# Two feed-forward halves around causal attention on eight cores: first query loads issued by ScalarE, and four score chunks kept instead of three

## The chip, the cores and the metric

The kernel runs on all 8 cores of one Trainium2 chip. Four cores share one batch row; each of them computes the whole attention of its row and its own 32 of the 128 columns of the last step, and no core waits for another. A time is the device time of the slowest core in microseconds. In the profile PE is the matrix engine (its weight loads apart, as PEld), DVE the vector engine, ACT the scalar engine, POOL the engine called GpSimd, and SP the engine that issues most of the transfers.

## What is computed

The reference is a residual sandwich over x of shape (2, 1024, 128):

```
x = x + 0.5 * ffn(layernorm(x))      # 127 routed tokens of 1024: small attention, then a 512-wide gelu layer
x = x + attention(layernorm(x))      # 16 heads of 8 columns, rotary embedding, causal softmax over 1024 tokens
x = x + 0.5 * ffn(layernorm(x))
```

The change lies in the middle step. With q and k after the rotary embedding, it is

```
scores = einsum('bhqd,bhkd->bhqk', q, k) / sqrt(8)
attn = softmax(where(causal, scores, -inf), axis=-1)
out = einsum('bhqk,bhkd->bhqd', attn, v)
```

## The kernel before

**The middle step, from projection to scores.** The 1024 tokens are worked on in two halves of 512. For each half PE projects queries and keys, and DVE and POOL add the rotary terms. Each result, in float32, is then split into three bf16 parts (high, middle, low) that together hold it: ACT rounds the high part (`high`), the difference goes on (`remainder`), ACT rounds the middle part (`middle`), and the rest is the low part (`low`, by POOL for queries and by DVE for keys). All parts lie in one buffer, `parts_cmp`. SP stores every part to a scratch tensor in memory, `qk_parts` (`store_part`, line 417: one transfer for each half, each of queries and keys, and each part). From there the parts come back stacked, three times three of them on 72 partitions, so that one bf16 product sums all nine products of parts: `load_keys` (line 389) and `load_queries` (line 396), three transfers of each for a unit.

**Units, tiles and chunks.** A unit is one group of four heads for one half of the queries, in the order of `UNITS`: two of the first half, four of the second (long, over all keys), two of the first. Each unit goes through two passes. The first finds the maxima: PE makes 16 score tiles of 128 queries (`score_tile`), four tile banks being in turn, and DVE takes the maximum of each (`tile_max`, line 861). POOL splits the maxima into three bf16 parts, PE turns them (`turn_max`), ACT copies them out (line 1039), and SP writes them under the queries as three more rows (line 433). The second pass makes the scores again, turned, with the maximum already taken off (`score_chunk`), in chunks of up to 512 queries; ACT takes the exponential (`exps`, line 1028) into one of the kept buffers of `p_buf`, POOL zeroes what lies behind the diagonal (line 586), and PE multiplies by the values in pieces of 256 (`values`, line 1384). When a unit's pieces are summed, ACT copies the sum out (line 1045), PE turns it (line 1398) and DVE divides by the row sums (`normalise`, line 872).

**What sets the order.** Each engine runs its own program in order and waits on semaphores. The order of the attention is written out by hand, as one letter a step, in `STEPS`: `t` a tile, `s` a part of a score chunk, `p` a piece of the value product, `m` and `x` the maxima's turning and splitting, `k` the zeroing, `z` the turning of a finished unit, `w` a filler product that keeps PE busy. All engines walk the same list and take their own steps from it. `BANKS` gives the score bank of every `s`, `m` and `z`. `CHUNKS_KEPT` says how many chunks of exponentials are kept: ACT waits before chunk e until the values of chunk e - 3 are done (line 1027).

**The queues around the change.** SP stores the first half's six parts, waits for all six to land (line 426), loads units 0 and 1, stores the second half's six parts, waits, loads unit 2, and then goes on unit by unit. ACT runs `high`, `middle` for the first half, then for the second, then copies V out of PSUM in two halves (`values`, line 1006). PE waits for both copies of V (line 1415) before it walks `STEPS`, and in the first tile for the unit's keys and queries (lines 1320 and 1321).

## Time and profile before

| | |
|---|---|
| median of 3 runs (lowest to highest) | 242.55 us (241.96 to 243.52) |
| the profiled execution's own time | 242.1 us |
| its span, slowest of 8 cores (core 6) | 240.4 us (238.2 to 240.4) |
| PE busy, of the span | 215.7 us, 90% |
| DVE busy | 177.6 us, 74% |
| ACT busy | 128.3 us, 53% |
| POOL busy | 68.5 us, 28% |
| longest wait of PE put down to a transfer (queries, line 396) | 3.9 us, once |

The time is the span and what lies around it, 1.7 us in this execution. Busy shares are means over stages that have different limits, so the table only says which engines come into question. A busy PE is one that has products in flight, not one at its full rate. The stretch from the first score tile to the attention's last product is about half of the span; what is said of it is read from windows and timelines.

### The profile page before, as it was taken

What the parts mean: (1) busy time and instruction counts of PE and PEld (TensorE: products, weight loads), DVE (VectorE), ACT (ScalarE), POOL (GpSimd) and SP (SyncE); (2) the same over time, 40 slices, a digit from 0 to 9 for tenths busy, and PEclk for the clock granted to TensorE, in tenths of its full rate; (3) what the DMA queues carried; (4) which work ended last, traced back from release to release, by engine and by line L of the source; (5) the groups of instructions that cost most, each with busy time, mean ns of one, the idle gap of its engine ahead of it and who ended that gap; (6) DMA issues with size and microseconds to landing.
All of it is one profiled execution on the core that took longest, in us unless ns stands there. A gap on an engine that the chain in (4) does not pass through costs nothing.

```text
span 240.4 us, 4993 instructions; the slowest of 8 cores (238.2 to 240.4 us)
## 1 busy us (share of the span) xinstructions
PE 215.7 (90%) x1775; PEld 117.7 (49%) x1784; DVE 177.6 (74%) x599; ACT 128.3 (53%) x303; POOL 68.5 (28%) x135
## 2 busy tenths in 40 slices
PE   6666999798876999999999999999999999789985
PEld 2326967563342433433344445445545565377672
DVE  6997687474865999999897787897840078886943
ACT  3630377313450044728867776875879953205931
POOL 4883280023572114140041023023115351005000
PEclk9995899999996799999999999999999999999999
DMA  3984000000236431305001001000000000000000
GB/s 98 267 189 156 0 3 3 0 0 0 87 128 188 135 123 55 98 1 151 1 3 51 3 1 52 3 0 5 0 5 3 3 1 3 0 0 3 1 3 22
DMA packets 6774, 11.08 MB, mean 46 GB/s; under 512 B 2172, under 2 KB 4572, under 8 KB 6493
## 3 DMA queue, kind: packets, MB, share of 16 engines
q1 hardware_dynamic: 6749, 10.76, 15.5%
q8 instruction: 14, 0.23, 0.4%
q14 instruction: 11, 0.09, 0.1%
HBM read 8.86 MB, written 1.70 MB: 44 GB/s over the span
## 4 chain that ended last, share of the span: by engine, by line
PE 41%; issue 7%; DVE 5%; POOL 2%; POOLq 0%; ACT 0%; DVEq 0%
PE psum L1068 26%; PE psum L1384 12%; PE psum L1398 1%; POOL rstd L514 1%; DVE stats L626 1%; DVE slots_t L675 1%; POOL shared L530 1%; DVE xa L882 1%; DVE parts_cmp L655 1%; PE psum L1404 0%; POOL base L536 0%; DVE slots_t L679 0%; DVE mv L630 0%; POOL base L537 0%; PE psum L1082 0%
## 5 line engine op out<-in xcount | busy, mean ns | idle before, releaser
L861 DVE CUSTOM_DVE_ANT_0 hidden<-psum,diagmask 128x128 bf16<-128x128 f32 (+7 forms) x128 | 89.0, 754 | 16.0 <-PE psum L1068 13.9
L1028 ACT ACTIVATE shared<-psum 128x512 f32<-128x512 f32 x144 | 74.9, 607 | 26.6 <-PE psum L1068 26.1
L1068 PE MATMUL psum<-k,q 72*128 72x512 bf16 (+1 forms) x192 | 50.4, 340 | 5.2 <-DMA q<-qk_parts 3.9
L1068 PE MATMUL psum<-q,k 75*128 75x512 bf16 (+2 forms) x192 | 45.5, 327 | 0.1
L1384 PE MATMUL psum<-shared,v 128*32 128x256 f32 (+1 forms) x640 | 37.8, 363 | 0.2 <-ACT rope_c L1045 0.2
L1068 PE MATMUL psum<-ones 128*128 128x512 bf16 x114 | 33.9, 410 | 2.4 <-DVE ones L789 2.1
L1068 PEld LDWEIGHTS psum<-k,q 72*128 72x128 bf16 x192 | 15.6, 100 | 29.8 <-DVE mx L861 15.2
L586 POOL TENSOR_SCALAR_AFFINE_SELECT shared<-shared 128x512 f32<-128x512 f32 x32 | 19.8, 635 | 31.0 <-ACT shared L1028 30.8
L1068 PEld LDWEIGHTS psum<-q,k 75*128 75x128 bf16 x192 | 16.4, 97 | 18.5 <-ACT shared L1028 6.3
L1384 PEld LDWEIGHTS psum<-shared,v 128*32 128x32 f32 x640 | 16.9, 109 | 16.1 <-issue 6.7
L597 POOL CAST max_of<-mx 128x16 bf16<-128x16 f32 x8 | 1.6, 196 | 63.1 <-DVE mx L861 54.9
L1068 PEld LDWEIGHTS psum<-ones 128*128 128x128 bf16 x122 | 11.9, 105 | 12.5 <-issue 3.8
L655 DVE SCALAR_TENSOR_TENSOR parts_cmp<-psum,xn,later 128x512 bf16<-128x512 f32 (+7 forms) x16 | 12.0, 811 | 0.7 <-PE psum L1082 0.7
L949 ACT ACTIVATE shared<-shared,nmx 128x127 f32<-128x127 f32 x32 | 12.3, 386 | 0.1
L521 POOL TENSOR_TENSOR rs<-ms,neghalf 128x1 f32<-128x1 f32 x4 | 2.3, 564 | 32.0 <-DVE ms L661 32.0
L908 ACT ACTIVATE xn<-xa,nmr,rstd 128x128 f32<-128x128 f32 x16 | 6.5, 482 | 8.4 <-POOL nmr L516 8.4
L514 POOL TENSOR_TENSOR rstd<-veps,neghalf 128x4 f32<-128x4 f32 x6 | 6.3, 1048 | 16.2 <-DVE veps L634 16.2
L861 DVE DVE_READ_ACCUMULATOR2_ANT mx<- 128x1 f32 x128 | 10.6, 83 | 0.0
L1068 PE MATMUL psum<-xn,slots_t 128*128 128x141 f32 x32 | 6.3, 371 | 4.2 <-DVE slots_t L675 4.2
L928 ACT ACTIVATE ht<-psum,ln 128x128 f32<-128x128 f32 x2 | 0.7, 367 | 17.0 <-PE psum L1180 17.0
L1039 ACT ACTIVATE shift<-psum 48x128 bf16<-48x128 f32 x8 | 2.1, 268 | 13.5 <-PE psum L1068 13.4
L1068 PE MATMUL psum<-shared,wqk 128*128 128x512 f32 x16 | 7.4, 603 | 2.0 <-ACT shared L985 2.0
(200 smaller groups left out, 306.9 us busy)
## 6 DMA issues: line engine op xcount, KB each, us to landing
k<-qk_parts SPq DMA_DIRECT2D x24, 96.0 KB
q<-qk_parts SPq DMA_DIRECT2D x24, 96.0 KB
qk_parts<-parts_cmp SPq DMA_DIRECT2D x12, 128.0 KB, 2.1
masks<-in_masks SPq DMA_DIRECT2D x1, 1024.0 KB, 8.0
rope_c<-in_rope SPq DMA_DIRECT2D x1, 1024.0 KB
xa<-in_x SPq DMA_DIRECT2D x2, 256.0 KB, 3.3
fw<-in_fw SPq DMA_DIRECT2D x2, 256.0 KB, 7.8
fwo<-in_fwo SPq DMA_DIRECT2D x1, 256.0 KB, 6.8
```

The lines of the kernel that those rows point to most:

```text
L514: P.tensor_tensor(half(rstd, h), half(veps, h), neghalf[:, 0:HB], ALU.pow).then_inc(rstd_ready, 1)
L530: P.tensor_tensor(ktm[:, hs], kt[:].unsqueeze(1).to_broadcast([128, HG, 128]), headmask[:, hs].unsqueeze(2).to_broadcast([128, HG, 128]), ...
L586: last = P.affine_select(out=v, in_=v, compare_op=ALU.is_ge, fill=0.0, base=0, pattern=[[0, HG], [1, 128]], channel_multiplier=-1)
L626: V.bn_stats(stats[:, k], x[:, k]).then_inc(vec_step, 1)
L655: V.scalar_tensor_tensor(cmp[:, CMP_AT[k]:CMP_AT[k + 1]], wrow[:, 128 * k:T], xn[:, k, AUX_W:AUX_W + 1], later[:, 0:T - 128 * k], ALU.is_l ...
L675: V.tensor_scalar(slots_t[:, k], iota_row[:], rcol[:, k:k + 1], None, ALU.is_equal).then_inc(slots_t_ready, 1)
L861: V.tensor_tensor_reduce(out=junk_v[:, x % 3, 0:n], in0=psum[:, first_bank:first_bank + (n + 511) // 512].rearrange("p a c -> p (a c)")[:, ...
L908: last = A.activation(xn[:, k, 0:D], x[:, k], ACT.Identity, bias=nmr[:, k:k + 1], scale=rstd[:, k:k + 1])
L949: last = A.activation(prob[:, h, 0:KEEP], sc[:, h, 0:KEEP], ACT.Exp, bias=nmx[:, h:h + 1], scale=-1.0, accum_out=prob_sum[:, h:h + 1])
L1028: A.activation(p_buf[:, e % CHUNKS_KEPT, n * m:n * m + n, 0:512 // n], bank(BANK_OF["st", e, m][0]).rearrange("p (j q) -> p j q", j=n), AC ...
L1068: return M.matmul(out, w, m, start=start, stop=stop)
L1384: last = M.matmul(psum[VW * j:VW * j + VW, OUTPUT_BANK, q:q + hi - lo], v_set[:, kb, HG * g + j], p_buf[:, e % CHUNKS_KEPT, j, lo:hi], sta ...
```

## The change

Three things change together.

1. The store of the first half's low queries, and the three loads of unit 0's queries, leave SP's program and are issued by ACT, in a new function `send_first_queries` between the first half's `middle` and the second half's `high`. Every store now has a semaphore of its own, so a load can wait for one part.
2. SP, with five stores left for the first half, waits for the three of the keys, loads unit 0's keys, then waits for the three of the queries and loads unit 1.
3. Four chunks are kept. The fourth buffer is laid over the first 4096 of `parts_cmp`'s 6144 columns, where the stored parts lie; ahead of the first exponential that goes there (chunk 3) ACT waits for the second half's six stores. `STEPS` and `BANKS` are written anew. The list has the same 144 `s`, 72 `p`, 128 `t`, 24 `k` and 8 each of `m`, `x` and `z`; it has 20 `w` where 23 stood.

```
-CHUNKS_KEPT = 3
+CHUNKS_KEPT = 4
...
 STEPS = (
-    "ststsppppssttststtstsppmxssssssppkmsssppskssszkpppskssszsppskssTksppssssspkJsspkpkpnppzz")
...
+    "tststtsppstststsppxppmsszssssspkppssskssspkpppskszszsssssskTspkpppsssskJpsksppkpnppzz")
...
-        p_buf = shared[:].rearrange("p (c j q) -> p c j q", c=3, j=HG)
+        p_buf = [a.rearrange("p (j q) -> p j q", j=HG)
+                 for a in (*(shared[:, HG * 512 * c:HG * 512 * (c + 1)] for c in range(3)), parts_cmp[:, 0:HG * 1024].bitcast(f32))]
...
-        stored_parts = [[sem(f"stored_parts{w}{h}") for h in range(2)] for w in range(2)]
+        stored_parts = [[[sem(f"stored_parts{w}{h}{p}") for p in range(PARTS)] for h in range(2)] for w in range(2)]
...
-            keys_sent = []
+            keys_sent = [(0, 0)]
...
-                             parts[:, which, p, cols]).then_inc(stored_parts[which][h], 16)
+                             parts[:, which, p, cols]).then_inc(stored_parts[which][h][p], 16)
...
             for h in range(2):
                 for p in range(PARTS):
                     for which in range(2):
-                        store_part(h, which, p)
-                for which in range(2):
-                    sp.wait_ge(stored_parts[which][h], 16 * PARTS)
-                for u in (range(FIRST_LONG), range(FIRST_LONG, AHEAD))[h]:
+                        if (h, which, p) != (0, 0, 2):
+                            store_part(h, which, p)
+                for p in range(PARTS):
+                    sp.wait_ge(stored_parts[1][h][p], 16)
+                if h == 0:
+                    load_keys(0, 0)
+                for p in range(PARTS):
+                    sp.wait_ge(stored_parts[0][h][p], 16)
+                for u in (range(1, FIRST_LONG), range(FIRST_LONG, AHEAD))[h]:
                     load_unit(u)
...
+            def send_first_queries():
+
+                ac.wait_ge(low_q_ready, 1)
+                ac.dma_start(qk_scr[0, 0, :, :, 2].rearrange("g d j t -> (g d) j t"),
+                             parts[:, 0, 2, 0:TH]).then_inc(stored_parts[0][0][2], 16)
+                for a in range(PARTS):
+                    ac.wait_ge(stored_parts[0][0][a], 16)
+                    src = qk_scr[0, 0, 0, :, a].rearrange("d j t -> d (j t)")
+                    ac.dma_start(q_set[HD * PARTS * a:HD * PARTS * (a + 1), 0, 0].rearrange("p j t -> p (j t)"),
+                                 src.unsqueeze(1).to_broadcast([HD, PARTS, HG * TH])).then_inc(queries_loaded[0], 16)
+
             high(0)
             tokens_turned(1)
             high(1)
             middle(0)
             middle(1)
+            send_first_queries()
             high(2)
             high(3)
             middle(2)
...
                 x = TAKEN_BEFORE["st", e, m]
                 ac.wait_ge(st_ps, x + 1)
+                if m == 0 and e == 3:
+                    for which in range(2):
+                        for p in range(PARTS):
+                            ac.wait_ge(stored_parts[which][1][p], 16)
                 if m == 0 and e >= CHUNKS_KEPT:
 
                     ac.wait_ge(prob_free, e - CHUNKS_KEPT + 1)
-                A.activation(p_buf[:, e % CHUNKS_KEPT, n * m:n * m + n, 0:512 // n], bank(BANK_OF["st", e, m][0]).rearrange("p (j q) -> p j q", j=n),
+                A.activation(p_buf[e % CHUNKS_KEPT][:, n * m:n * m + n, 0:512 // n], bank(BANK_OF["st", e, m][0]).rearrange("p (j q) -> p j q", j=n),
...
-                                            p_buf[:, e % CHUNKS_KEPT, j, lo:hi], start=(c == 0 and n == 0),
+                                            p_buf[e % CHUNKS_KEPT][:, j, lo:hi], start=(c == 0 and n == 0),
```

On SP, the first half's stores and what follows them before, with the semaphores that a row waits for (`stored_parts10` are the keys' stores of the first half, `stored_parts00` the queries'):

```order
L417 DMA qk_parts<-parts_cmp 32x4x512 [waits hi_ready] x2
L417 DMA qk_parts<-parts_cmp 32x4x512 [waits mid_ready] x2
L417 DMA qk_parts<-parts_cmp 32x4x512 [waits low_q_ready]
L417 DMA qk_parts<-parts_cmp 32x4x512 [waits low_k_ready]
L389 DMA k<-qk_parts 24x2048 [waits stored_parts10,stored_parts00]
L389 DMA k<-qk_parts 24x2048 x2
L396 DMA q<-qk_parts 24x1x2048 x3
L389 DMA k<-qk_parts 24x2048 x3
```

and the same place now (`stored_parts102` is the keys' low part of the first half):

```order
L418 DMA qk_parts<-parts_cmp 32x4x512 [waits hi_ready] x2
L418 DMA qk_parts<-parts_cmp 32x4x512 [waits mid_ready] x2
L418 DMA qk_parts<-parts_cmp 32x4x512 [waits low_k_ready]
L390 DMA k<-qk_parts 24x2048 [waits stored_parts102,stored_parts101,stored_parts100]
L390 DMA k<-qk_parts 24x2048 x2
L390 DMA k<-qk_parts 24x2048 [waits stored_parts002,stored_parts001,stored_parts000]
L390 DMA k<-qk_parts 24x2048 x2
L397 DMA q<-qk_parts 24x1x2048 x3
```

One store and three query loads are gone, and the first key load waits for the keys' stores alone.

On ACT, from the first half's middle parts to the copies of V, before:

```order
L1001 ACTIVATE parts_cmp<-shared 128x512 [waits rem_q_ready]
L1001 ACTIVATE parts_cmp<-shared 128x512 [waits rem_k_ready]
L995 ACTIVATE parts_cmp<-shared 128x512 [waits rot_q_ready]
L995 ACTIVATE parts_cmp<-shared 128x512 [waits rot_k_ready]
L1001 ACTIVATE parts_cmp<-shared 128x512 [waits rem_q_ready]
L1001 ACTIVATE parts_cmp<-shared 128x512 [waits rem_k_ready]
L1006 ACTIVATE v<-psum 128x64x8 [waits v_set_clear,v_ps] x2
```

and now:

```order
L1007 ACTIVATE parts_cmp<-shared 128x512 [waits rem_q_ready]
L1007 ACTIVATE parts_cmp<-shared 128x512 [waits rem_k_ready]
L1018 DMA qk_parts<-parts_cmp 32x4x512 [waits low_q_ready]
L1023 DMA q<-qk_parts 24x1x2048 [waits stored_parts000]
L1023 DMA q<-qk_parts 24x1x2048 [waits stored_parts001]
L1023 DMA q<-qk_parts 24x1x2048 [waits stored_parts002]
L1001 ACTIVATE parts_cmp<-shared 128x512 [waits rot_q_ready]
L1001 ACTIVATE parts_cmp<-shared 128x512 [waits rot_k_ready]
L1007 ACTIVATE parts_cmp<-shared 128x512 [waits rem_q_ready]
L1007 ACTIVATE parts_cmp<-shared 128x512 [waits rem_k_ready]
L1012 ACTIVATE v<-psum 128x64x8 [waits v_set_clear,v_ps] x2
```

Four transfers stand between the first half's middle parts and the second half's high parts, each behind a wait.

On PE, among the fourth unit's tiles (`k,q`), where the maxima of unit 2 are turned (`ident_bf,max_of`) and a finished unit is (`ident,rope_c`), before:

```order
L1068 MATMUL psum<-ident_bf,max_of 48x128
L1068 MATMUL psum<-q,k 128x256 x2
L1068 MATMUL psum<-k,q 128x512 x2
L1421 MATMUL psum<-ones,diagmask 128x512 x2
L1068 MATMUL psum<-k,q 128x512
L1068 MATMUL psum<-k,q 128x128
L1384 MATMUL psum<-shared,v 32x256 x4
L1068 MATMUL psum<-k,q 128x512
L1068 MATMUL psum<-k,q 128x256
L1398 MATMUL psum<-ident,rope_c 128x128 x4
```

and now:

```order
L1090 MATMUL psum<-ident_bf,max_of 48x128
L1090 MATMUL psum<-k,q 128x512 x2
L1406 MATMUL psum<-shared,v 32x256 x4
L1090 MATMUL psum<-k,q 128x512
L1090 MATMUL psum<-k,q 128x128
L1420 MATMUL psum<-ident,rope_c 128x128 x8
L1090 MATMUL psum<-k,q 128x512
L1090 MATMUL psum<-k,q 128x256
L1090 MATMUL psum<-q,k 128x512 x2
L1090 MATMUL psum<-k,q 128x512
```

The two fillers on line 1421 are gone, and two finished units are turned one behind the other where one was.

## Rows read from the trace of the kernel before

**Rows 1.** busy time by stretch of the slowest core: length, busy (instructions), clock, DMA

```profile
core 6: us, PE busy (x) PEld busy (x) DVE busy (x) ACT busy (x) POOL busy (x), PEclk, DMA share, GB/s
70.50:74.50 4.00, 0.06 (x2) 0.05 (x2) 0.89 (x1) 0.63 (x2) 3.09 (x2) 0.90 0.54 142
74.50:80.50 6.00, 6.00 (x20) 2.69 (x21) 5.08 (x23) 0.00 (x0) 0.00 (x0) 0.50 0.55 184
...
84.00:104.00 20.00, 19.08 (x143) 7.08 (x142) 19.66 (x56) 10.22 (x21) 5.14 (x11) 1.00 0.28 84
...
120.00:140.00 20.00, 19.93 (x192) 8.65 (x194) 16.46 (x35) 14.90 (x31) 3.31 (x8) 1.00 0.06 17
...
176.00:193.60 17.60, 17.54 (x201) 9.49 (x200) 3.39 (x16) 16.76 (x37) 6.34 (x13) 1.00 0.01 3
```

**Rows 2.** timeline of PE around the first tile: start, length, instruction, idle before

```profile
69.73 0.81 PE L1068 MATMUL psum<-ones 128*128 128x512 bf16 x3
74.48 0.80 PE L1068 MATMUL psum<-k,q 72*128 72x128 bf16 x3 [3.94 <-DMA q<-qk_parts]
```

**Rows 3.** timeline of SP, stores and loads: start and length of the issue

```profile
64.51 1.25 SPq L417 DMA_DIRECT2D qk_parts<-parts_cmp  x2
...
65.16 1.25 SPq L417 DMA_DIRECT2D qk_parts<-parts_cmp  x2
...
68.02 1.15 SPq L389 DMA_DIRECT2D k<-qk_parts  x3
69.21 2.19 SPq L396 DMA_DIRECT2D q<-qk_parts  x3
```

**Rows 4.** timeline of ACT, POOL and DVE over the first half's parts

```profile
67.08 1.32 ACT L995 ACTIVATE parts_cmp<-shared 128x512 bf16<-128x512 f32 x2 [3.27 <-POOL shared L556]
...
70.06 1.06 ACT L1006 ACTIVATE v<-psum 128x512 f32<-128x512 f32 x2
...
63.34 1.16 POOL L570 TENSOR_TENSOR parts_cmp<-shared,parts_cmp 128x512 bf16<-128x512 f32 x1 [0.74 <-ACT parts_cmp L1001]
...
63.92 1.12 DVE L834 TENSOR_TENSOR parts_cmp<-shared,parts_cmp 128x512 bf16<-128x512 f32 x1
```

**Rows 5.** issues of stores (L417) and of query loads (L396): nanoseconds, landing

```profile
L417 SPq DMA_DIRECT2D qk_parts<-parts_cmp x12: 528/601/1182, 61.2 to 78.0; - x12
...
DMA to landing us min/median/max: 2.1/2.1/3.1
...
L396 SPq DMA_DIRECT2D q<-qk_parts x24: 635/646/753, 69.2 to 147.4; - x24
```

**Rows 6.** DVE's tile maxima by width, 74.7 to 82.3: busy, mean ns, idle before

```profile
L861 DVE CUSTOM_DVE_ANT_0 hidden<-psum,diagmask 128x512 bf16<-128x512 f32 x4 | 2.8, 690 | 0.4 <-PE psum L1068 0.3
L861 DVE CUSTOM_DVE_ANT_0 hidden<-psum,diagmask 128x384 bf16<-128x384 f32 x4 | 2.2, 554 | 0.2 <-PE psum L1068 0.2
```

**Rows 7.** chain of waits from 104 us: start, length, group

```profile
107.24 0.38 PE psum L1421
...
109.24 0.44 PE psum L1398 x4
...
112.74 0.57 PE psum L1384 x8
...
120.52 1.00 PE psum L1384 x16
```

**Rows 8.** SP's stores of the second half, and ACT's first exponentials

```profile
75.45 3.17 SPq L417 DMA_DIRECT2D qk_parts<-parts_cmp  x5
...
87.56 5.02 ACT L1028 ACTIVATE shared<-psum 128x512 f32<-128x512 f32 x10 [3.37 <-PE psum L1068]
```

**Rows 9.** busy time by stretch of core 3 (columns as in the first group)

```profile
70.00:74.00 4.00, 2.06 (x8) 0.53 (x7) 1.12 (x6) 0.20 (x1) 2.62 (x1) 0.87 0.54 157
74.00:81.00 7.00, 6.94 (x28) 2.65 (x29) 6.67 (x33) 0.00 (x0) 0.38 (x2) 0.76 0.51 160
```

**Rows 10.** the page's costliest groups: ACT's exponentials

```profile
L1028 ACT ACTIVATE shared<-psum 128x512 f32<-128x512 f32 x144 | 74.9, 607 | 26.6 <-PE psum L1068 26.1
```

More of the change, by code:

```diff
@@ L125 @@
 STEPS = (
-    "ttttttwtwttwtwtwttwtwtwttwtwtwtxtwwwwmttttwtwtwttwtwtwsssttsstxssktstsspkmttkpttptpstsstsstpktssptstpkttppxtst"
-    "mstwwtkptzsstsssttsspststsstspppstsststsstspptsxststksstmppkppppststsstksstspstsstpptsstsstsppssttssstsppppxts"
-    "ststksstzmtksspppkpptsststssstsppststssstspptsststsstsppttstxsstkttststzmttpkppppsttttsssttksppttxstsstztsttst"
-    "ststsppppssttststtstsppmxssssssppkmsssppskssszkpppskssszsppskssTksppssssspkJsspkpkpnppzz")
+    "ttttttwtwttwtwtwttwtwtwttwtwtwtxtwtwwmtttwtwtwttwtwtwsstsststxstksstmpkptststpktsstpptsststsksstsptkstpktptptx"
+    "tmtptzztsstssstsstspststsstsspstsststsstppkppxpptmstsstsstspkpsktsststsstppptsststsstsppstsststsstsppppxpptmss"
+    "tstksstspkptsststksstsppptsststsstsppstsststsstsppppxpsttmtststttsksttstsppkptsttsstkztsttstsstpxpptmststtstts"
+    "tststtsppstststsppxppmsszssssspkppssskssspkpppskszszsssssskTspkpppsssskJpsksppkpnppzz")
 BANKS = (
-    "01201201201201201201201201021021021021021021021021021021021021021021021021021010210210210210210210210210212012"
-    "01201201201201201342013420134201304213204132041320")
+    "01201201201201201201201201201201201201201201201201201201201201201201201201201201201201201201201201201201201201"
+    "20120120120120123401234012340123401243012430124301")
 def attention_plan():
@@ L584, in hide_later @@
                 for at in diagonals(e):
-                    v = p_buf[:, e % CHUNKS_KEPT, :, at:at + 128]
+                    v = p_buf[e % CHUNKS_KEPT][:, :, at:at + 128]
                     last = P.affine_select(out=v, in_=v, compare_op=ALU.is_ge, fill=0.0, base=0,
```

## The prediction, made before the changed kernel was run

> **What bounds the kernel now.** I read the windows first, stage by stage. The change touches the stage from 61 us, where the first halves of the rotated queries and keys go out to memory, to 194 us, where the attention's last products end; the reader should see three regimes in it [rows 1]. From 70.5 to 74.5 no engine works much: PE is busy 0.06 of 4 us. From 84 to 104 DVE sets the pace, 19.66 of 20 us, with PE at 19.08. From 120 on PE does: 19.93 of 20 us, DVE 16.46; and from 176 to 193.6 it is 17.54 of 17.6, with ACT close behind at 16.76. So an idle stretch ahead of the first tile is paid in full: what follows is paced by DVE and then by PE, both in a fixed order, and starts when the first tile starts.
>
> Then the timeline around that stretch. PE's last filler ends at 69.73 + 0.81 = 70.54, and its first score tile starts at 74.48, after 3.94 us that end with a load of queries [rows 2]. What fills them stands on SP. Its last two stores, low queries and low keys, run from 65.16 to 66.41; their landing lets the key loads go at 68.02, and the query loads stand behind those from 69.21 to 71.40 [rows 3]. The last of the three starts near 71.40 - 0.65 = 70.75, so 3.7 us pass from the start of its issue to PE's start. ACT is not idle all that time, however: its two copies of V end at 70.06 + 1.06 = 71.12, and PE's program waits for both (line 1415) before any tile [rows 4]. That is the next wait in line.
>
> **The change, part by part.** *Issue moved to ACT.* The low queries are ready when POOL ends them, 63.34 + 1.16 = 64.50, the low keys when DVE does, 63.92 + 1.12 = 65.04 [rows 4]. ACT has been free since its middle parts and waits for the former. No row shows ACT issuing a transfer, so I take SP's prices: 0.60 us for a store (0.53 to 1.18), 0.65 for a query load (0.64 to 0.75), 2.1 us from a store to its landing (at most 3.1) [rows 5]. Then:
> - ACT: store 64.55 to 65.15; first two query loads, whose parts were stored long before, to 66.55; the third waits for the low part's landing, 64.55 + 2.1 = 66.65, and ends near 67.35. It lands by the 3.7 us above at 70.35.
> - SP: the middle keys' store begins at 64.51 and takes 0.6, the low keys go at 65.11 instead of 65.81, land at 67.2, and the three key loads (1.15 us together) run from 67.3 to 68.45. The last starts at 68.07; no row gives a key load's landing, so I bound it by the store's 2.1 and the query load's 3.7: 70.2 to 71.8.
> - What is queued behind ACT's waits: its next copy, the second half's high queries, starts at 67.08 now and then starts at 67.4. The V copies end 0.3 us later, at 71.4; the second half's stores come later on SP than these copies in either case, and do not feel it.
>
> So PE starts at 71.5 (V copies, 71.4, with the keys at 70.2 to 71.8), not at 74.48: **3.0 us less**. The ends: 2.1, where the low queries land after 3.1 us and ACT is held 1 us longer; 3.3, where ACT is held not at all and V ends at 71.12. The loads of later units and the second half's stores move forward on SP with the keys, so none of them becomes the next late thing.
>
> What the rule on shared hardware would make of this: SP's issue slices are all this trace has, no row shows two issuers at once. The Trainium skill, "Perfetto Trace Analysis", section "DMA Instruction — HWDGE (DVE, Sync)", says that one descriptor generator serves both sequencers and is locked by one at a time, the wait for it being part of the shown slice. By that rule the gain would be that of the third rival below, 1.8 us instead of 3.0.
>
> *The clock.* From 74.5 to 80.5 PE's granted clock is 0.50, the 1.2 GHz level, after PE had stood for 3.94 us; before it was 1.00 [rows 1, 2]. DVE stands in that stretch for want of tiles: 0.4 us ahead of the 512-wide ones and 0.2 ahead of the 384-wide ones [rows 6]. With PE idle for 1 us instead of 3.94 I expect the clock to stay at 2.4 GHz, and DVE, which paces this stage, to get the **0.6 us** back. The ends are 0 and 0.9, all that DVE stands there by the windows (6.00 - 5.08).
>
> *The order with four kept chunks.* The work is the same: 144 score parts, 72 pieces of the value product, 128 tiles. Counted in the two strings: 20 fillers instead of 23, of which two (line 1421, 0.38 us in its row) stood in PE's way at 107 us [rows 7]; and 28 runs of value pieces instead of 32, where a lone piece takes 0.57 us and the second of a pair only 1.00 - 0.57 = 0.43, so a run costs 0.14 to begin [rows 7]. That is 0.4 + 0.56, some 1 us, if PE alone set the pace. Until about 104 us DVE does, and the new order gives DVE the normalising of a unit's output earlier, between tiles. I take half, **0.5 us**; the ends are 0 and 1.5 (by the 65th tile the new order has also put one part, two pieces and a turn more behind it). The fourth buffer lies where the stored parts lay, and ACT waits there for the second half's stores: these are issued by 78.6 and land 2.1 later, before the first exponential at all, 87.56 [rows 8]. That wait costs nothing, even with all of it 3.5 us earlier.
>
> **The sum:** 242.1 - 3.0 - 0.6 - 0.5 = 238.0 against the profiled run's own 242.1. The median of the three runs shown is 242.55, 0.45 above it, and I carry that over: 238.4.
>
> **The rivals.** 1% is 2.4 us here, about what a measurement can tell from no change.
> - *The clock falls all the same* (0.20). On core 3 PE was busy for 2.06 of the 4 us ahead of the first tiles, idle for half as long as on core 6, and its clock still averaged 0.76 after [rows 9]. PE's first six tiles have no fillers between them. For it: that row. Against: the gap left is 1 us. Then 0.6 is lost: 239.0.
> - *Four chunks give the tail more than it saves* (0.10). After the last tile the new order leaves 21 value pieces and 5 turns, the old one 19 and 4: 2 x 0.43 + 0.44 = 1.3 us more for a PE that is full there [rows 1, 7]. It costs nothing if the last tile comes that much earlier. It costs it all where ACT, at 74.9 / 144 = 0.52 us an exponential, holds the stretch before it back [rows 10]. Then 242.1 - 3.0 - 0.6 + 1.3 = 239.8, or 240.2.
> - *The two issuers take turns* (0.10). Middle keys to 65.11, low queries to 65.71, low keys to 66.31, two query loads to 67.6, the third to 68.4, only then the keys, the last of them starting at 69.2 and landing by the 3.7 at 72.9; ACT is held until 68.4, V ends at 72.4. PE starts between 72.4 and 72.9, a gain of 1.8, and with 2 us of idle the clock falls: 242.1 - 1.8 - 0.5 = 239.8, or 240.25.
> - *ACT is the wrong place* (0.05), the one on the other side. The V copies stand behind ACT's four issues. If one costs ACT 1.6 us, ACT is released at 64.55 + 6.4 = 70.95, 3.9 later than now, and V ends at 75.0, after today's start: from there the change loses. At 2.2 us each, release is at 73.35, V ends at 77.4 and PE starts 2.9 late: 242.55 + 2.9 - 0.5 = 245. Against it: no issue of a store or query load on SP took over 1.18 us [rows 5].
>
> That the change does not do what it says is no case here: both tables and the issues are in the program's order as described.
>
> **Numbers.** My forecast, 238.4, has 0.55; its own range is 237.0 (ends of all three terms at their best, 242.1 - 3.3 - 0.9 - 1.5 = 236.4, with 0.45 carried 236.85) to 239.4 (start gain 2.1). The range for 8 in 10 takes in the second and the third rival on the high side and some run to run spread (241.96 to 243.52 before) on either: 236.6 to 240.8. Faster by over 1% is below 240.1: the forecast, the clock and a quarter of the two rivals that end just above that line, 0.55 + 0.20 + 0.05 = 0.80. The other three quarters are within 1%: 0.15. Slower: 0.05.
>
> **What would show it.** In the new profile: a load of queries issued by ACT three times between 65 and 67.5; the key loads on SP near 67.3 and before any query load there; PE's wait ahead of its first tile ending near 71.5 and put down to ACT's V copy or the keys, not to queries; a granted clock of 1.00 in the 6 us after that; DVE without idle in the first 16 tiles; no row of line 1421's filler; the attention's last product some 4 us earlier, near 189.5. It is wrong if ACT's issue slices are far longer than SP's, if PE's gap is still above 2 us, or if PE has new idle time between the 104th us and the end of the attention.

## The result, and the profile after

The changed kernel takes **240.13 us** (median of 20 runs, 239.27 at the lowest) against 242.51 for the kernel before (20 runs, 241.68 to 243.52): a ratio of 0.9909 with a 95% interval of 0.9895 to 0.9922, so 2.2 us or 0.9% faster. The forecast was 238.4 us, 4.1 less than before; a little over half of that came (the medians differ by 2.4, the ratio gives 2.2). Many executions ran with a lower clock on the cores of one die or both; all comparisons below leave these cores and runs out.

The profiled execution took 240.43 us, its slowest core (core 6 again) 238.7. Busy time by stretch of that core, columns as in [rows 1]:

```profile
core 6: us, PE busy (x) PEld busy (x) DVE busy (x) ACT busy (x) POOL busy (x), PEclk, DMA share, GB/s
70.50:74.50 4.00, 0.75 (x5) 0.31 (x4) 1.32 (x3) 1.80 (x4) 3.65 (x2) 0.93 0.70 141
74.50:80.50 6.00, 6.00 (x20) 2.59 (x19) 5.36 (x25) 0.00 (x0) 0.25 (x1) 0.50 0.59 182
84.00:104.00 20.00, 19.43 (x154) 7.68 (x154) 19.63 (x55) 11.40 (x23) 5.82 (x12) 1.00 0.28 78
120.00:140.00 20.00, 20.00 (x211) 8.91 (x203) 16.70 (x36) 13.69 (x28) 3.55 (x10) 1.00 0.06 17
176.00:193.60 17.60, 17.43 (x220) 10.43 (x213) 3.60 (x16) 16.29 (x34) 7.37 (x14) 1.00 0.01 3
```

Against [rows 1]: the empty stretch ahead of the first tile is nearly as empty (PE 0.75 of 4 us, it was 0.06), and the six microseconds after it still run at 0.50, the 1.2 GHz level. From 84 to 104 PE does more beside the same DVE, 19.43 of 20 us where it did 19.08. The transfer engines are busier in the empty stretch, 0.70 where they were 0.54.

PE around its first tile (start, length, instruction, idle before and what ended it), to be laid beside [rows 2]:

```profile
70.10 0.81 PE L1090 MATMUL psum<-ones 128*128 128x512 bf16 x3
74.16 1.55 PE L1090 MATMUL psum<-k,q 72*128 72x128 bf16 x6 [3.25 <-DMA k<-qk_parts]
```

The wait is 3.25 us instead of 3.94 and ends with a load of keys, where a load of queries ended it. SP's and ACT's timeline, answering to [rows 3] and [rows 4]:

```profile
61.56 4.90 SPq L418 DMA_DIRECT2D qk_parts<-parts_cmp  x5
69.06 2.49 SPq L390 DMA_DIRECT2D k<-qk_parts  x6
71.59 2.17 SPq L397 DMA_DIRECT2D q<-qk_parts  x3
...
64.89 0.64 ACTq L1018 DMA_DIRECT2D qk_parts<-parts_cmp  x1
65.57 2.63 ACTq L1023 DMA_DIRECT2D q<-qk_parts  x3
68.24 1.15 ACT L1001 ACTIVATE parts_cmp<-shared 128x512 bf16<-128x512 f32 x2 [4.06 <-POOL shared L562]
...
71.23 1.07 ACT L1012 ACTIVATE v<-psum 128x512 f32<-128x512 f32 x2
```

ACT sends unit 0's query loads from 65.57 to 68.20; SP sent them from 69.21 before [rows 3], so they go out 3.6 us sooner. But the key loads, forecast for 67.3, go at 69.06, later than the 68.02 of before. The chain of waits (start, length, what) says what they waited for:

```profile
64.94 0.60 SPq L418
65.59 3.38 DMA qk_parts<-parts_cmp
69.06 0.34 SPq L390
69.45 0.35 SPq L390
69.84 4.07 DMA k<-qk_parts
73.92 0.25 issue
74.16 6.89 PE psum L1090 x22
```

The low keys' store is issued at 65.59, lands 3.38 us later (its median was 2.1 before, [rows 5]), and the last of the three key loads lands 4.07 us after its issue. These two landings are the chain; no engine's work stands in it.

**Where the 2.4 us are.** The first tile is counted from SP's first store, since cores reach that store up to 2.5 us apart. The four stretches are worked out from the start times of SP's first store, of DVE's 1st, 17th and 49th tile maximum, and of the moments (means and variances) that DVE takes of the last feed-forward's second half. They are means over the 8 cores before, and over 16 cores (two profiled executions) after:

| stretch, us | before | after | difference | forecast |
|---|---|---|---|---|
| first store to 1st tile | 13.36 | 12.47 | -0.9 | -3.0 |
| 1st to 17th tile (low clock) | 7.38 | 7.53 | +0.15 | -0.6 |
| 17th to 49th tile | 22.40 | 22.47 | +0.1 | } -0.5 |
| 49th tile to last moments | 97.47 | 95.90 | -1.6 | } |

The sum is -2.2. The last stretch is the same on every core to 0.02 us, before and after.

### The profile page after: what moved, and what is told of

Its sections match the earlier page's. It is cut to its first block, busy times and chain, and to the rows that moved or that the text cites. A ratio compares the mean times of both kernels' runs of the same rounds, so it can differ in the third digit from the quotient of the medians.

```text
span 238.7 us, 4993 instructions; the slowest of 8 cores (236.4 to 238.7 us)
## 1 busy us (share of the span) xinstructions
PE 214.8 (90%) x1773; PEld 117.6 (49%) x1781; DVE 177.9 (75%) x599; ACT 128.2 (54%) x303; POOL 68.4 (29%) x135
## 4 chain that ended last, share of the span: by engine, by line
PE 58%; DVE 16%; issue 9%; DMA 6%; ACT 5%; POOL 4%; SPq 1%; POOLq 0%; DVEq 0%
PE psum L1090 40%; PE psum L1406 14%; DVE parts_cmp L661 4%; DVE hidden L867 3%; DMA rb<-in_rb 3%; ACT shared L955 2%; DVE slots_t L681 2%; DMA k<-qk_parts 2%; DMA qk_parts<-parts_cmp 1%; PE psum L1420 1%; DVE scr L646 1%; POOL rstd L520 1%; DVE stats L632 1%; ACT xn L914 1%; POOL shared L536 1%
## 5 line engine op out<-in xcount | busy, mean ns | idle before, releaser
L1050 ACT ACTIVATE shared<-psum 128x512 f32<-128x512 f32 x108 | 56.8, 607 | 12.0 <-PE psum L1090 11.5
L1090 PE MATMUL psum<-k,q 72*128 72x512 bf16 (+1 forms) x192 | 51.6, 341 | 4.2 <-DMA k<-qk_parts 3.3
L1090 PE MATMUL psum<-q,k 75*128 75x512 bf16 (+2 forms) x192 | 46.7, 327 | 0.3 <-DVE rope_c L880 0.3
L1406 PE MATMUL psum<-shared,v 128*32 128x256 f32 (+1 forms) x480 | 28.6, 362 | 0.2 <-ACT rope_c L1067 0.2
L592 POOL TENSOR_SCALAR_AFFINE_SELECT shared<-shared 128x512 f32<-128x512 f32 x24 | 14.9, 634 | 31.2 <-ACT shared L1050 30.2
L1050 ACT ACTIVATE parts_cmp<-psum 128x512 f32<-128x512 f32 x36 | 19.2, 602 | 2.8 <-PE psum L1090 2.6
L1406 PEld LDWEIGHTS psum<-shared,v 128*32 128x32 f32 x480 | 13.0, 109 | 11.7 <-issue 4.6
L1406 PE MATMUL psum<-parts_cmp,v 128*32 128x256 f32 (+1 forms) x160 | 10.3, 362 | 0.0
```

Source lines behind the costliest of these rows:

```text
L592: last = P.affine_select(out=v, in_=v, compare_op=ALU.is_ge, fill=0.0, base=0, pattern=[[0, HG], [1, 128]], channel_multiplier=-1)
L1050: A.activation(p_buf[e % CHUNKS_KEPT][:, n * m:n * m + n, 0:512 // n], bank(BANK_OF["st", e, m][0]).rearrange("p (j q) -> p j q", j=n), AC ...
L1090: return M.matmul(out, w, m, start=start, stop=stop)
L1406: last = M.matmul(psum[VW * j:VW * j + VW, OUTPUT_BANK, q:q + hi - lo], v_set[:, kb, HG * g + j], p_buf[e % CHUNKS_KEPT][:, j, lo:hi], sta ...
```

## The experiments

A time is the median of its runs, with their count; the span is the mean over the cores of all executions, with its standard error and their count; the three stretches are means over the cores of the profiled executions. The kernel before stood beside each of the three groups of runs, and its mean span was 239.46, 239.36 and 239.40 there.

| kernel | time (runs) | span (cores) | first store to 1st tile | 1st to 17th | 49th to moments |
|---|---|---|---|---|---|
| before | 242.51 (20) | 239.4 ± 0.1 | 13.36 | 7.38 | 97.47 |
| the change | 240.13 (20) | 236.77 ± 0.10 (156) | 12.74 | 7.58 | 95.90 |
| the change again | 239.68 (2) | 236.95 ± 0.16 (38) | 12.20 | 7.48 | 95.90 |
| issue alone | 241.98 (3) | 238.48 ± 0.12 (78) | 12.13 | 7.50 | 97.48 |
| order alone | 242.21 (1) | 238.13 ± 0.19 (30) | 13.57 | 7.58 | 95.90 |
| old lists, four chunks | none | 239.18 ± 0.26 (24) | 13.36 | 7.44 | 97.47 |
| before, no late fillers | none | 239.44 ± 0.23 (22) | | | |
| before, 12 fillers | 242.08 (5) | 238.85 ± 0.11 (87) | 13.66 | 7.03 | 97.47 |
| unit 1 later | 239.38 (1) | 236.94 ± 0.18 (46) | 12.02 | 7.59 | 95.90 |
| no query loads by ACT | 244.91 (4) | 238.14 ± 0.37 (54) | 10.53 | 6.74 | 95.90 |
| the same, rows of maxima first | none | 239.8 to 245.7 (4) | 10.33 | 6.58 | 95.90 |
| 12 fillers | 239.19 (1) | 236.23 ± 0.13 (40) | 12.44 | 6.65 | 95.90 |
| 12 fillers again | 238.51 (1) | 236.21 ± 0.16 (24) | 12.19 | 6.58 | 95.90 |
| unit 1 later, 12 fillers | 241.48 (6) | 237.35 ± 0.15 (92) | 12.38 | 7.01 | 95.90 |

**The two halves apart.** The issue alone: the kernel before with the store and the three loads moved to ACT and the order of SP's stores and loads as in the change, but three chunks and the old lists.

```diff
+            send_first_queries()
...
-                        store_part(h, which, p)
+                        if (h, which, p) != (0, 0, 2):
+                            store_part(h, which, p)
```

> The kernel before with the moved issue alone (ACT's store and query loads, keys ahead on SP); three chunks and the old order. Theory A (the trace of the change: the key loads land 4.1 us after the last issue, so the start gains little, and the rest of the gain is the order's): counted from the first store, PE's first tile comes 0.6 us earlier than before, the clock still falls, the time is 242.0 to 242.3. Rival B (the start is worth what was forecast and the new order eats it again): the first tile comes 2 to 3 us earlier and the time is 239 to 240.5.

The ratio is 0.9981 (0.9948 to 1.0014) and the span 1.0 lower. The first tile comes 1.2 us earlier, which lies between the two theories and nearer to A. Core 0, PE at its first tile and the stretch from there:

```profile
72.62 1.35 PE L1086 MATMUL psum<-k,q 72*128 72x128 bf16 x6 [2.39 <-DMA k<-qk_parts]
...
73.50:79.50 6.00, 5.94 (x19) 2.52 (x19) 5.24 (x27) 0.00 (x0) 0.64 (x1) 0.50 0.56 188
```

The issue brings 1.2 us at the first tile here and 0.6 and 1.2 in the two profiles of the whole change, and the granted clock is 0.50 after 2.39 us of waiting for keys, too.

The order alone: four chunks and the new lists, with the issue as before.

```diff
-CHUNKS_KEPT = 3
+CHUNKS_KEPT = 4
...
-    "mstwwtkptzsstsssttsspststsstspppstsststsstspptsxststksstmppkppppststsstksstspstsstpptsstsstsppssttssstsppppxts"
+    "tmtptzztsstssstsstspststsstsspstsststsstppkppxpptmstsstsstspkpsktsststsstppptsststsstsppstsststsstsppppxpptmss"
```

> The kernel before with four kept chunks and the new lists alone; every store and load on SP as before. Theory A: the stretch from the 49th tile to the end of the second half's projection is 1.6 us shorter, the start is as before, the time is 240.8 to 241.1. Rival B: the order is worth 0.5 us or costs something, 242.0 to 243.

The span is 1.3 lower and the last stretch takes exactly the change's 95.90, as theory A has it. The one run's time, 242.21, falls in the range of rival B, and one run can't tell the two apart; the span over 30 cores and the stretch, equal to 0.02 us on four cores, speak for A. The halves add up: -1.0 and -1.3 against -2.4 to -2.6 of the whole.

> The changed kernel again, on the same chip as the parts, so that parts and whole are compared side by side. If the parts add (issue alone -1.0 us of span, order alone -1.3), the whole has -2.3 of span against the kernel before and about 240.1 us; if they help or hinder each other, the whole differs from -2.3 by more than 0.4. The first tile comes 12.7 us after SP's first store (before: 13.4), the stretch from the 49th tile to the second half's moments takes 95.9 us (before: 97.5).

Its span, beside the parts, is 2.4 under the kernel before: neither half hides or helps the other. Its first tiles come at 12.20, nearer to the issue alone than the first profile of the change did.

**Which part of the order.** The fourth buffer with the old lists, and the old kernel without the two fillers of line 1421:

```diff
-CHUNKS_KEPT = 3
+CHUNKS_KEPT = 4
...
```

> The kernel before with the fourth kept buffer (laid over the stored parts, ACT's added wait included) and all six stores waited for one by one, but the old lists of steps and banks and the old issue of transfers. Theory lists: the order on PE is the list's, and ACT's wait for the values of chunk e - 3 was never what came last, so the buffer by itself gives nothing: 242.5 us and 97.5 us from the 49th tile to the second half's moments; the 1.6 us of the new order are the lists' alone (which need the fourth buffer). Rival buffer: ACT runs ahead of PE with one more chunk free and PE's waits for exponentials shrink: up to the 1.6 us of the new order, 95.9 us in that stretch.

```diff
-    "mstwwtkptzsstsssttsspststsstspppstsststsstspptsxststksstmppkppppststsstksstspstsstpptsstsstsppssttssstsppppxts"
+    "msttkptzsstsssttsspststsstspppstsststsstspptsxststksstmppkppppststsstksstspstsstpptsstsstsppssttssstsppppxts"
```

> The kernel before without the two fillers of line 1421 (among the fourth unit's tiles), nothing else. Theory path: they stand in PE's way and their 0.38 us come off the time: 242.1 us, the stretch from the 49th tile to the second half's moments 97.1 us instead of 97.5. Rival cover: DVE paces that stretch up to about 104 us and PE catches up behind it, so nothing comes off: 242.5 and 97.5.

The buffer alone gives nothing: 97.47 to 97.48 on each of the four cores, as before. So the gain needs the lists. The second kernel's span, 239.44 ± 0.23 against 239.40 ± 0.20 beside it, leans to "nothing comes off", but 0.38 lies within what the two errors leave open. Its profile, in which every core had a lower clock, leans the same way: five of its cores, at a mean granted clock of 0.86, take 111.14 to 111.15 us from the 49th tile to the moments, and the six cores at that clock in the two kernels with the fillers and the old lists (issue alone; old lists, four chunks) take 111.14 to 111.16. At that clock the two fillers cost nothing. What the lists do on PE can be read from the 17th tile to the last moments, where both kernels do the same tiles, parts and pieces. Core 6, before and then after (columns as in [rows 1]):

```profile
82.27:202.05 119.78, 117.66 (x1093) 54.61 (x1095) 92.14 (x273) 83.04 (x166) 27.65 (x66) 1.00 0.10 30
...
82.17:200.48 118.31, 116.38 (x1091) 54.49 (x1092) 92.83 (x272) 83.06 (x166) 27.63 (x66) 1.00 0.10 30
```

The stretch is 1.47 shorter; PE is busy 1.28 less and stands 0.19 less. The lists have three fillers and four runs of value pieces fewer there, and the prediction counted some 1 us of PE for two of the fillers and the runs. By the kernel without late fillers those two do not shorten the stretch, which leaves 0.56 of that count (the runs) against the 1.5 measured; what makes the rest is not shown.

**Why the start gains 0.9 to 1.2 and not 3.** Two candidates crowd the keys on the transfer engines: unit 1's loads, which SP sends right behind the keys, and ACT's query loads, which go out beside the low keys' store. First, unit 1's loads moved behind the second half's stores:

```diff
-                for p in range(PARTS):
-                    sp.wait_ge(stored_parts[1][h][p], 16)
                 if h == 0:
+                    for p in range(PARTS):
+                        sp.wait_ge(stored_parts[1][h][p], 16)
                     load_keys(0, 0)
-                for p in range(PARTS):
-                    sp.wait_ge(stored_parts[0][h][p], 16)
+
+            for h in range(2):
+                for which in range(2):
+                    for p in range(PARTS):
+                        sp.wait_ge(stored_parts[which][h][p], 16)
                 for u in (range(1, FIRST_LONG), range(FIRST_LONG, AHEAD))[h]:
```

> The change, with unit 1's key and query loads issued on SP behind the second half's stores instead of right behind unit 0's keys. Theory A1 (unit 0's keys are slowed by the loads issued right behind them): the keys land 1 us earlier, the first tile is 1 us earlier counted from the first store, and the time is 239.1, unless unit 1's own loads then come late for the 17th tile. Rival A2 (they are slowed by ACT's query loads ahead of them on the same DMA engines): the first tile stays where it is, the time is 240.1 or, with unit 1 late, up to 241.

The first tile comes at 12.02, within 0.2 of the change again and of the issue alone (0.7 ahead of the first profile of the change). So holding back unit 1's loads does not bring the missing 2 us. It does not clear them either: the second half's stores now follow the keys at once, at 67.1 to 69.1 us on the eight cores where the change has them at 71.9 to 73.8, so other transfers took the place of unit 1's loads. Next, ACT's three loads left out:

```diff
+            P.memset(q_set[0:STACK, 0, 0].rearrange("p j t -> p (j t)"), 0.25).then_inc(queries_loaded[0], 16 * PARTS)
...
-                for a in range(PARTS):
-                    ac.wait_ge(stored_parts[0][0][a], 16)
-                    src = qk_scr[0, 0, 0, :, a].rearrange("d j t -> d (j t)")
-                    ac.dma_start(q_set[HD * PARTS * a:HD * PARTS * (a + 1), 0, 0].rearrange("p j t -> p (j t)"),
-                                 src.unsqueeze(1).to_broadcast([HD, PARTS, HG * TH])).then_inc(queries_loaded[0], 16)
```

> The change, but unit 0's three query loads by ACT are left out (POOL fills that unit's queries with a constant at the start, so that part of the scores is not the reference's); all else is as in the change, ACT's store of the low queries too. Theory shared engines: the query loads of ACT run on the same transfer engines as the low keys' store and the key loads and lengthen both. Then the low keys' store lets the keys go 2.2 us after its issue begins rather than 3.0, the last key load lands some 2.5 us after its issue rather than 4.1, ACT is not held and copies V 1.1 us earlier, and the first tile comes 10 to 10.8 us after SP's first store instead of 12.7: about 2 us more gain, near 238. Rival own queue: the stores land late because there are two issuers at once (ACT's store beside SP's), or the key loads are slow by themselves; then without the query loads the store still takes 2.8 to 3.0 us, and the first tile comes 12.2 to 12.7 us after the first store: 239.8 to 240.1.

Core 0, PE at its first tile and ACT's copies of V:

```profile
72.76 1.24 PE L1086 MATMUL psum<-k,q 72*128 72x128 bf16 x6 [0.72 <-ACT v L1013]
...
71.57 1.06 ACT L1013 ACTIVATE v<-psum 128x512 f32<-128x512 f32 x2
```

The first tile comes at 10.53, about 2 us sooner, and here the forecast stands as it was made: on five of eight cores PE's wait is 0.69 to 0.73 us and ended by the copy of V (on two by the keys, 1.14 and 1.54). From the low keys' store to the first key load 2.36 us pass (before 2.23; in the two profiles of the change 2.99 and 2.89), and from there to the first tile 4.16 (5.78 and 5.32). So ACT's query loads are what holds the keys up: they go out beside the low keys' store, and in the change they are still under way when the key loads start (core 6: ACT's queue moves packets until 70.58 us, the key loads go at 69.06). The Trainium skill, "DMA: Bandwidth & Descriptors", section "Issuing engines are not separate DMA queues", says it in general: transfers started by different engines run on the same 16 engines and interleave, and a second issuer saves issue time alone. The trace agrees, with 3.6 us of earlier issue and 0.9 of earlier start.

This kernel is nonetheless slower than before, 1.0097 (1.0056 to 1.0137), which nobody expected. Two things stand behind it. Its first store comes at 62.5 us of the span, mean of the eight cores, where it comes at 60.5 and 60.6 in the two profiles of the change, so the span does not show the 2 us won at the first tile; why that store is late stays open (on core 0 POOL is done with the constant at 23.1 and then stands for 3.5 us). And on some cores the clock falls later on. Core 1 and core 0 from 90 to 102 us, and what PE waited for on core 1 ahead of that:

```profile
90.00:102.00 12.00, 12.00 (x72) 4.50 (x71) 6.67 (x14) 4.04 (x8) 1.85 (x3) 0.50 0.26 77
...
90.00:102.00 12.00, 11.81 (x116) 4.84 (x108) 11.68 (x27) 7.34 (x15) 4.35 (x7) 1.00 0.26 77
...
85.73 0.60 PE L1086 MATMUL psum<-q,k 75*128 75x512 bf16 x2 [0.71 <-DMA q<-shift]
```

and the same row on core 3:

```profile
85.02 0.61 PE L1086 MATMUL psum<-q,k 75*128 75x512 bf16 x2 [0.76 <-DMA q<-shift]
```

On two cores of eight (1 and 5) the clock fell, at 88.6 and 88.8 us, and where the change needs 22.4 us from the 17th to the 49th tile, the slower of these took 29.4. Both had waited for the rows of maxima (`shift`), 0.71 and 1.01 us; core 0 waited 0.47 and kept its clock, but so did core 3 after 0.76. So such a wait came ahead of both falls and is not enough by itself. SP had those rows behind unit 2's loads. Putting them between unit 2's keys and queries:

```diff
-                for u in (range(1, FIRST_LONG), range(FIRST_LONG, AHEAD))[h]:
-                    load_unit(u)
+                if h == 0:
+                    load_unit(1)
+                else:
+                    for n in range(2):
+                        if (n, 0) not in keys_sent:
+                            keys_sent.append((n, 0))
+                            load_keys(n, 0)
...
+                if u == 0:
+                    load_unit(2)
```

> The kernel without ACT's query loads once more (unit 0's queries are a constant, so that part of the scores is not the reference's), with one edit: SP issues unit 2's keys, then the maxima's rows of unit 0, then unit 2's queries, where the rows came after both. Theory next wait: the long stretch of low clock from 88.6 us on single cores came after PE had waited 0.5 to 1.0 us near 85 us for those rows, which stood behind unit 2's loads; with the rows issued about 1 us sooner that wait is gone, no core has a low clock between 80 and 110 us, and no core's span is above 239: 238.7 to 239.4 us instead of 244 to 245. Rival own fall: the clock falls in that stretch because PE has been kept busy through the first tiles, whatever it waits for; then single cores again take 242 to 244 us of span.

A miss: the four cores compared take 239.8 to 245.7 us of span, none of them the 239 or less that was expected. The wait for the rows is gone, but core 4 then shows:

```profile
89.47 0.43 PE L1093 MATMUL psum<-k,q 72*128 72x512 bf16 x2 [1.98 <-DMA q<-qk_parts]
...
80.58 1.12 SPq L390 DMA_DIRECT2D k<-qk_parts  x3
83.09 0.81 SPq L444 DMA_DIRECT2D q<-shift  x1
83.95 2.08 SPq L397 DMA_DIRECT2D q<-qk_parts  x3
...
91.00:104.00 13.00, 13.00 (x74) 4.92 (x75) 8.04 (x16) 4.12 (x9) 1.85 (x3) 0.50 0.25 74
```

Now unit 2's queries are the late ones: SP waits from 81.70 to 83.09 for the rows to be ready, with the queries behind it. PE stood 1.64 to 1.98 us, and the clock fell on all four. Each fall in this stretch, in both kernels, came behind such a wait, and the change with fillers, below, keeps PE as busy through the first tiles and has no fall here. So the clock's own fall, the rival, is the weaker reading; but no run took the wait away and left the rest of this kernel as it is, so that the wait brings the fall is argued, not shown. What is shown is that this edit only made another transfer of SP's queue the late one.

**The clock.** Twelve fillers instead of four ahead of the first tile, in the change:

```diff
-            keep_warm(4, 6)
+            keep_warm(12, 6)
```

> The change with 12 instead of 4 fillers on PE ahead of its first tile (8 x 0.21 = 1.7 us more of them, in a gap of 1.5 to 4.1 us on the eight cores). Theory C (PE's idle gap is what lowers the clock, and the low clock costs DVE 0.9 us in the first 16 tiles): the granted clock stays at 1.00 on the cores with the short gaps at least, DVE's idle there goes, and the time falls by 0.3 to 0.9, to 239.2 to 239.8. Rival D (the clock falls all the same, or the fillers push the first tile back on the cores with short gaps): 240.1 to 240.6.

> The change with twelve fillers instead of four ahead of the first tile, a second time, since the first had one comparable run only (239.19 us). Theory clock: the median lies at 239.0 to 239.6, 0.6 to 1.0 under the changed kernel's 240.1, and 236.2 of mean span against the change's 236.8 to 236.9; the stretch from the first to the 17th tile takes 6.6 to 7.0 us instead of 7.6. Rival: fillers that keep the clock up move the low clock into a later, denser stretch on some core of the eight, as in the two kernels whose transfers were changed as well; then single cores take 2 to 6 us longer and the median is at or above 240.1.

Core 2 of the second run, PE's fillers, its first tile, and the seven microseconds from there:

```profile
69.47 2.75 PE L1090 MATMUL psum<-ones 128*128 128x512 bf16 x12
73.28 1.24 PE L1090 MATMUL psum<-k,q 72*128 72x128 bf16 x6 [1.06 <-DMA k<-qk_parts]
...
73.50:80.50 7.00, 6.66 (x31) 1.83 (x30) 6.97 (x35) 0.00 (x0) 1.08 (x2) 1.00 0.58 190
```

No core waits longer than 1.06 us here, where the 16 of the change waited 0.8 to 4.1. The granted clock stays at 1.00, DVE is busy 6.97 of 7 us, and the first 16 tiles take 6.58 us on every core, 0.9 less than in the change. The length of the wait is not what decides, though. Core 4 of the change again, with four fillers, and core 1 of the first run with twelve, the first tile and the seven microseconds from there:

```profile
71.89 1.24 PE L1090 MATMUL psum<-k,q 72*128 72x128 bf16 x6 [0.81 <-DMA k<-qk_parts]
71.90:78.90 7.00, 6.83 (x29) 2.89 (x30) 6.57 (x31) 0.00 (x0) 1.35 (x1) 0.76 0.57 175
...
74.12 0.84 PE L1090 MATMUL psum<-k,q 72*128 72x128 bf16 x5 [1.72 <-DMA k<-qk_parts]
74.10:81.10 7.00, 6.64 (x31) 1.94 (x31) 6.73 (x33) 0.00 (x0) 0.33 (x1) 1.00 0.53 167
```

The clock fell after 0.81 us in the one and stayed after 1.72 in the other. Of the fourteen cores with twelve fillers one lost it, after 1.45 us. The mean span falls by 0.5 to 0.7, the two times are 239.19 and 238.51, one run each. By its span this is the fastest kernel of all that ran. One of its cores waited 0.75 us near 84.6 us for the rows of maxima, so the next late transfer is close by here, too.

The same edit on the kernel before:

> The kernel before with twelve fillers instead of four ahead of the first tile, nothing else. Theory clock: the low clock of the first 6 us costs DVE its idle there whatever the order of the loads; the fillers shorten PE's idle of 3.9 us to about 2, and where that keeps the clock, 0.5 to 0.8 us are gained: 241.7 to 242.0. Where 2 us of idle are enough for the clock to fall, nothing: 242.5, with the granted clock at 0.50 in the 6 us from the first tile as before. Rival: fillers have no part in it and the gain seen with them in the change came from the transfers: no difference, though the clock stays at 1.00.

Cores 4 and 3, from the first tile on:

```profile
73.70:80.70 7.00, 6.88 (x25) 2.68 (x23) 6.32 (x30) 0.00 (x0) 0.00 (x0) 0.61 0.53 169
...
72.00:79.00 7.00, 6.66 (x31) 1.84 (x30) 7.00 (x35) 0.00 (x0) 0.20 (x1) 1.00 0.51 165
```

The wait left is 0.4 to 2.6 us; on three of eight cores (after 0.40, 1.08 and 1.90 us) the clock stays at 1.00 from the first tile on, on five (after 2.05 to 2.61) it falls for a part of the stretch. The mean span is 0.5 lower, but the ratio is 0.9997 (0.9960 to 1.0033): the slowest core sets the time, and on some cores the clock still falls.

Last, both edits together, unit 1's loads later and twelve fillers:

> The change with both of the edits that were tried apart: unit 1's loads behind the second half's stores, and twelve fillers instead of four ahead of the first tile. Theory clock: the fillers keep the granted clock at 1.00 through the first tiles and give 0.6 to 0.8 us, the later loads 0 to 0.2: 239.2 to 239.5 and 3.2 to 3.5 us of span under the kernel before. Rival: with the first tile some tenths earlier the fillers themselves stand in its way (the last filler ends when the first tile starts, no idle between), and this kernel is at or above the one with fillers alone.

The rival came true, though by another mechanism than it named: 241.48. On core 4

```profile
82.04 0.27 PE L1093 MATMUL psum<-k,q 72*128 72x128 bf16 x1 [2.46 <-DMA q<-qk_parts]
...
79.60:82.00 2.40, 0.00 (x0) 0.00 (x0) 1.18 (x6) 0.00 (x0) 0.83 (x4) 0.94 0.65 162
82.00:88.00 6.00, 5.74 (x18) 2.48 (x20) 3.70 (x17) 0.27 (x1) 0.00 (x0) 0.50 0.16 51
```

PE is through unit 0's 16 tiles at 79.6 and stands 2.46 us for unit 1's queries; then the clock falls, and DVE is busy 3.70 of 6 us. The late loads cost nothing as long as the first tiles were slow.

## Why the prediction was right or wrong

- **Direction and range: right**, 240.13 lies in 236.6 to 240.8. The size was 2.4 of 4.1, and by its own sign (PE's gap still above 2 us) the prediction was wrong: the gap is 3.25 on core 6. That the total lies in the range is in part luck: the start and the clock brought 2.9 us less than forecast, the order 1.0 more. "Faster by over 1%", given 0.80, was missed by little: 0.9%, with an interval of 0.78 to 1.05.
- **The start (3.0 forecast, ends 2.1 to 3.3; 0.9 measured): the step that failed.** The order of the issues held, and ACT's came close: its store at 64.89 for 64.55, its loads between 65.57 and 68.20 for 65.15 to 67.35. What failed are the two landings, taken as if ACT's loads did not touch them. For the low keys' store the prediction took its rows' median, 2.1 us; with ACT's loads beside it, it took 3.38 on core 6 and 2.1 to 4.1 on the 16 cores of the two profiles. The last key load, bounded by 2.1 and 3.7, took 4.07. The rows held a warning: their longest store took 3.1 us, and on core 6 before the two stores that follow unit 1's loads (74.84 and 75.45) took 2.90 and 2.60. The kernel without ACT's loads has its first tile 10.5 us after the first store, where the prediction has it at 71.5 - 61.2 = 10.3, so the rest of the step's reasoning held, the copy of V included.
- **The clock (0.6 forecast, ends 0 to 0.9; a loss of 0.15 measured): wrong**, and by the first rival's outcome. It hung on a wait of 1 us; the wait stayed at 3.25. The price holds: where the clock stays at 1.00, 0.9 us come back. The condition does not hold as it was put: after 0.7 to 0.8 us the clock stayed on four cores without query loads by ACT and fell on a fifth and in the change again.
- **The order (0.5 forecast, ends 0 to 1.5; 1.5 measured): mis-sized.** The counted 1 us of busy PE was halved because DVE paces the stage to 104 us. For the two late fillers that reason fits: leaving them out of the old lists gave nothing. The rest gave more than its whole count of 0.56, and how the 1.5 divides between the runs of pieces and the earlier work (PE is busy 19.43 of 20 us from 84 to 104, before 19.08) was not separated.
- **The wait for the stored parts ahead of chunk 3 at nothing: right**, 97.47 with and without it.
- **The rivals.** That two issuers take turns gives 240.25, close to the time, but does not fit the stores: SP's at 64.94 and ACT's at 64.89 ran side by side at 0.60 and 0.64 us. ACT's first load, beside SP's last store (65.59), took 1.24 where the later ones took 0.65; that may be a turn waited for, or the first load's own cost, and it is 0.6 us once. By the rule of the Trainium skill's "Perfetto Trace Analysis", section "DMA Instruction — HWDGE (DVE, Sync)", an issue that finds the generator locked shows the wait in its own slice; the two stores show none, and the first load is the one row that could. ACT as the wrong place: its copies of V end at 72.30, 0.9 later than forecast, still well ahead of the keys.
- **The end**: the attention's last product ends at 195.1 us, before at 196.6, in these two executions. The 189.5 of the prediction was counted from 193.6, where a stretch of the table ends and not the attention.
- **The tail** got no slower: the last stretch as a whole is 1.6 shorter.

## What to carry to other kernels

A transfer that is issued sooner by a second engine lands in the same traffic: price its neighbours' landings with the new transfer beside them, not by the median of rows taken without it. Ahead of a dense stretch, a wait has two prices, its own length and a low clock that can follow it; more fillers ahead of the first tile gave back 0.9 us here, and on eight cores a remedy pays only if it works on the slowest one. When a start moves forward, look at every later transfer on the same queue: with tiles 2 us sooner, rows and loads that had been early enough now made PE wait, and one to three cores in eight took 5 to 7 us longer behind that.

## What was not expected of the hardware

- From the issue of the low keys' store to the first key load 2.2 to 2.3 us passed on all cores before, and 2.2 to 4.2 in the change, different from core to core in one execution (2.6 to 3.6 in the first profile, 2.2 to 4.2 in the second). Whether the transfer engines or the memory behind them are the shared thing was not separated.
- Waits of 0.7 to 2 us near 86 us were followed by 7 to 14 us at the 1.2 GHz level, far longer than the wait. Its length alone does not decide: 0.71 us on core 1 of the kernel without query loads by ACT was followed by such a fall, 0.76 us for the same rows on its core 3 by none.
